# Second attention of a two-layer kernel: score banks 3 to 4, banks for first scores and turns 3 to 2

## The diff under test

AHEAD goes from 3 to 4, so the second scores take banks 0 to 3, and `A_BANKS` gives up bank 3, so all turns alternate between banks 6 and 7. The first row turn, R0, now falls to bank 6, and TensorE waits before it until VectorE has added the third accumulation pair, which lay in that bank. As ScalarE's copy of the last group's second output half stands after unit AHEAD - 1, it moves from the third unit of a group to the fourth.

```diff
-        AHEAD = 3
+        AHEAD = 4
...
-        A_BANKS = (3, 6, 7)
+        A_BANKS = (6, 7)
...
                     if pair == TT // 2 - 2:
+                        pe.wait_ge(x_add, TT // 2 - 1)
                         turn(("R", 0))
```

## What the kernel has to compute

```python
x = x + _L0_attn_ref(xn, ...) + _L0_ffn_ref(xn, ...)      # layer 0
xn = _layernorm(x, axis=-1)
# layer 1: 4 batches of 256 tokens in its setup, here x is (1, 1024, 256)
q = split_heads(x @ w_q); k = split_heads(x @ w_k); v = split_heads(x @ w_v)   # 16 heads of 16
scores = jnp.einsum('bhqd,bhkd->bhqk', q, k) * scale
scores = jnp.where(causal, scores, -jnp.inf)
probs = jax.nn.softmax(scores, axis=-1)
attn = jnp.einsum('bhqk,bhkd->bhqd', probs, v)
x = x + attn.reshape(b, s, D_MODEL) @ w_o + _L1_ffn_ref(xn, ...)
```

## Where the time went without the edit

| what | value |
| --- | --- |
| median of the runs | 742.59 us |
| the profiled execution's own time | 742.41 us |
| span of the profile | 740.7 us |
| PE busy | 690.4 us (93%) |
| DVE busy | 583.5 us (79%) |
| ACT busy | 377.5 us (51%) |
| POOL busy | 209.2 us (28%) |
| DVE reductions of first scores (L1302) | x192, 95.8 us, mean 550 ns |
| ACT exponentials of second scores (L1039) | x192, 81.4 us, mean 497 ns |
| first exponential to last, start times | 596.4 to 724.9 us |

### One profiled run, no edit

One profiled execution on the slowest core, in us unless ns is written; L12 is line 12 of the kernel. 1 busy time (PEld: TensorE's weight loads), 2 busy tenths in 40 slices (PEclk: granted clock), 3 DMA queues, 4 the chain that ended last, 5 costly groups with the idle time before them and its releaser, 6 DMA issues. The chain is left out here.

```text
span 740.7 us, 11661 instructions
## 1 busy us (share of the span) xinstructions
PE 690.4 (93%) x4316; PEld 505.9 (68%) x4320; DVE 583.5 (79%) x1086; ACT 377.5 (51%) x795; POOL 209.2 (28%) x232
## 2 busy tenths in 40 slices
PE   7999999899999899999899979999987989899896
PEld 4888878788888788888788757888754443333225
DVE  7669998889998689998899996459677968778403
ACT  2565554455553555553755534346531455566673
POOL 6124111362312133212321113817135711111120
PEclk9999999999999999999999999999999999999999
DMA  5200010100010100000000004400979200000001
GB/s 199 79 1 1 1 37 2 60 2 0 3 35 1 61 1 1 1 1 1 1 1 1 0 1 120 109 0 35 204 172 227 48 3 1 3 3 1 2 1 58
DMA packets 14104, 27.36 MB, mean 37 GB/s; under 512 B 1832, under 2 KB 6952, under 8 KB 13920
## 3 DMA queue, kind: packets, MB, share of 16 engines
q1 hardware_dynamic: 13616, 24.25, 12.5%
q0 software_dynamic: 432, 2.36, 1.5%
HBM read 24.66 MB, written 4.21 MB: 39 GB/s over the span
## 5 line engine op out<-in xcount | busy, mean ns | idle before, releaser
L930 ACT ACTIVATE pth<-ps 128x512 fp32r<-128x512 f32 x144 | 82.8, 597 | 90.8 <-PE ps L1532 69.9
L916 ACT ACTIVATE prob<-ps,nmin 128x128 f32<-128x128 f32 (+7 forms) x128 | 94.0, 742 | 47.9 <-DVE nmin L1165 47.4
L739 POOL CAST oh<-on 128x512 fp32r<-128x512 f32 x32 | 27.3, 854 | 312.5 <-DVE on L1185 312.5
L1124 DVE SCALAR_TENSOR_TENSOR w<-hit,lut_sb,w 128x576 f32<-128x576 bf16 x128 | 110.1, 860 | 1.5
L1302 DVE TENSOR_REDUCE low<-ps 128x1 f32<-128x512 f32 (+3 forms) x192 | 95.8, 550 | 19.0 <-PE ps L1415 18.8
L1176 DVE TENSOR_TENSOR ptl<-ps,pth 128x512 fp32r<-128x512 f32 x144 | 95.7, 682 | 15.2 <-ACT pth L930 15.0
L1039 ACT ACTIVATE pt<-ps 128x512 f32<-128x512 f32 (+3 forms) x192 | 81.4, 497 | 43.1 <-PE ps L1415 42.2
L1165 DVE TENSOR_REDUCE nmin<-ps 128x1 f32<-128x640 f32 (+6 forms) x88 | 88.8, 1018 | 11.7 <-PE ps L1415 11.4
L1532 PE MATMUL ps<-ident,prob 128*128 128x128 f32 x576 | 81.7, 274 | 2.6 <-DVE ptl L1176 2.3
L1532 PEld LDWEIGHTS ps<-ident,prob 128*128 128x128 f32 x576 | 66.2, 140 | 14.4 <-DVE ptl L1176 6.9
L1415 PE MATMUL ps<-qs,ks 99*128 99x512 bf16 (+3 forms) x192 | 58.7, 336 | 10.5 <-DMA qs<-rows 6.2
(11 more groups left out here) (219 smaller groups left out, 1567.7 us busy)
## 6 DMA issues: line engine op xcount, KB each, us to landing
qs<-scratch SPq DMA_DIRECT2D x24, 128.0 KB, 8.8
ks<-scratch SPq DMA_DIRECT2D x24, 128.0 KB, 10.0
wq_st<-wqk SPq DMA_DIRECT2D x4, 640.0 KB, 4.3
idx_st<-idx SPq DMA_DIRECT2D x4, 576.0 KB, 4.9
wo_st<-wo SPq DMA_DIRECT2D x4, 512.0 KB, 3.3
share<-shares SPq DMA_DIRECT2D x4, 512.0 KB, 6.8
acc<-x SPq DMA_DIRECT2D x2, 512.0 KB, 4.4
w_st<-w SPq DMA_DIRECT2D x1, 1024.0 KB, 6.2
```

What stands on the lines that cost most here:

```text
L739: pool.tensor_copy(oh[:, u % 2, :], on[:]).then_inc(osplit, 1)
L916: ins = act.activation(probabilities(i, h), unit_scores(i, h0)[:, k, :, :], ACT.Exp, scale=-1.0, bias=nmin[:, i % 2, h:h + 1], accum_out=s ...
L930: act.activation(pth[:, b % PT_RING, :], src, ACT.Copy).then_inc(tr_h, 1)
L1124: dve.scalar_tensor_tensor(out=piece, in0=hit[:, half, :], scalar=lut_sb[:, j:j + 1], in1=piece, op0=ALU.mult, op1=ALU.add).then_inc(s_pie ...
```

## Timing with the edit

The edit cost 1.4% of the run time.

The kernel takes 752.77 us (752.04 to 754.83), against 742.67 us (740.41 to 746.14) for the kernel before, four executions of each: a ratio of 1.0139, with a 95% interval of 1.0106 to 1.0173. That is 10.1 us slower. The profiled execution took 752.18 us.

What follows compares the result with a forecast made beforehand. TensorE, in program order, bounds most of the second attention, with VectorE's reductions on the chain where first scores are wide. 3 + 0.7 + 0.6 + 0.2 - 2.5 = 2.0 us takes 742.6 to 744.6 us, range 740.0 to 749.0.

Steps and rivals of the forecast that it cites:

- two turn banks cost 1 us a group, 3 us in all: First three groups: two products last VectorE 1.2 us, not 1.8, into a value product; TensorE then blocks; 3 us slower.
- 14 reductions back to back: Three stretches of wide first scores where the chain passes through VectorE: 14 reductions in 8.69 us, 0.62 us each.
- a fourth unit of second scores gives 2.5 us back in the last group: Last group: a fourth unit covers part of each long value product; 2.5 of ScalarE's 10.7 us of waits come back.
- the first row turn comes 0.7 us later: R0 follows the addition at 591.09 us, so the row copy and the scores awaiting its DMA come 0.7 us later.
- meeting the row DMA a unit earlier adds 0.6 us: Later groups' first scores meet their DMA wait a unit earlier: about 0.2 us more in each of three, 0.6 us.
- the tail adds 0.2 us: The turns of the tail add 0.2 us.
- The strongest other way: Two banks suffice for VectorE; deeper score queue removes TensorE's exponential waits, 1.2 us a group, near 739 us; no own chance.

## Afterwards

### Why the prediction was right in its sign and wrong in its size

**The main cause.** The change makes the kernel 10.1 us slower (752.77 against 742.67 us) because the turns have two PSUM banks instead of three. Turns are what TensorE does for the next head group beside the current one: mostly first scores, 48 products a group, each of which VectorE reduces before its bank is free again. With that part of the change alone the kernel took 757.87 instead of 743.85 us. TensorE works in program order: it is held at a turn until VectorE has reduced the turn before last, and behind the turn stand the second scores (the products whose exponentials ScalarE takes, one a unit) and the value products. In the trace TensorE's loads waited 61 times for a reduction instead of 19, VectorE waited 52 times for a product instead of 32, and the three groups with turns grew by 5.0, 5.0 and 3.3 us.

**That two turn banks cost 1 us a group, 3 us in all, because VectorE runs dry during a value product: the failed step.** The three groups took 13.3 us more, of which the clock explains at most 1.7 us (below). The 1 us had been worked out from no row. That VectorE would idle and TensorE be held at the next turn came true; when this happens was wrong. The prediction counted how long VectorE lasts through a value product with two queued products instead of three. With value products cut to 128 columns in all but the first key block the loss did not shrink: 750.07 us with the change, 734.77 us without.

What counts is the round of one bank: product, reduction, next product took 0.43 + 0.69 + 0.06 = 1.18 us. In half of the first scores a 512-wide and a narrower one alternate, so with two banks every wide one there takes the same bank. In one place of the first group the wide products start 1.17 and 1.18 us apart, where they started 0.56 and 0.81 us apart with three banks. Over that whole stretch, 8 of the 11 steps between wide reductions are 1.16 to 1.18 us in the first group's pass, and with the short value products 10 of 11. The stretches with wide and narrow in turn hold 7.1 us of the loss; the stretches ahead of them, with up to three turns in a unit, hold 5.9 us, up to 1.7 of it the clock's, and no run takes these apart. Where all first scores are wide the two banks share them, and the loss is 0.3 us. That is where the prediction had found VectorE on the chain, in 14 reductions back to back; they took 8.83 us instead of 8.69.

With reductions of half the columns a wide one took 0.42 us instead of 0.68, the wide products started 0.90 us apart, and the loss fell from 10.1 to 5.0 us (742.51 us with the change, 737.48 without). So the loss follows the round. How much of the loss the reduction and the hand-over between the two engines would each bear is not separated, and a plan that puts the wide first scores into different banks was not tried.

The Trainium skill, "PSUM — Partial Sum Buffer", Terms, has eight banks for each partition and one bank as the most that one product may fill; the bank numbers of this kernel agree, 0 to 7, all in use, which is why a bank for one ring must come from the other.

**That a fourth unit of second scores gives 2.5 us back in the last group: right in sign and near in size.** The last group took 24.52 us instead of 26.51, 2.0 us less, at a like clock (0.93 and 0.94). The waits it was taken from were read too wide, though: the window from 686 to 727 us holds 12 us of the third group, and in the last group alone ScalarE waited 5.7 us for scores and 1.7 us for outputs, not 8.3 and 2.4. After the change these are 4.2 and 1.6 us. The prediction gave the groups with turns nothing of this. There TensorE's waits for exponentials fell from 35 to 19. All in all the fourth unit is worth about 3.7 us by the ratios, with two turn banks in both kernels (1.0189 against 1.0139), with an uncertainty as large as itself.

**That the first row turn comes 0.7 us later: right.** VectorE's addition starts at 588.91 us and its copy of the rows at 590.41, 1.50 us later, where it was 0.80 us. It doesn't show in the start of the second attention, because the expert stage ahead of it ended 2.2 us earlier in this execution, with the same instructions. Starts between 592.9 and 596.9 us appear in the traces of all kernels here, so this is no gain of the change.

**That meeting the row DMA a unit earlier adds 0.6 us: right in size, as a wait.** The four waits of TensorE for the DMA that brings a group's extra rows went from 6.2 to 6.8 us. From 1.25 us behind the end of one of them, 1.78 us long, the granted clock was 0.50, 1.2 GHz, for 3.42 us (window, length, busy us, clock, DMA share, GB/s):

```profile
635.14:636.39 1.25, 1.25 (x7) 0.55 (x7) 0.61 (x2) 0.83 (x2) 0.00 (x0) 0.99 0.00 0
636.39:639.81 3.42, 3.42 (x12) 1.35 (x12) 2.35 (x4) 1.34 (x3) 0.64 (x1) 0.50 0.02 5
639.81:642.00 2.19, 2.10 (x14) 0.53 (x13) 1.18 (x2) 1.06 (x3) 0.00 (x0) 1.00 0.00 0
```

A stretch at half clock costs at most half of itself, 1.7 us. 512-column products started 0.43 us apart there (636.79 to 637.22 us). The Trainium skill, "TensorE: Matmul & The Clock Gate", the section "Wait — 56ns, not 53.3ns?", gives 426.7 ns from start to start for 512 columns at the lower clock, and this trace agrees.

**That the tail adds 0.2 us: nothing to be seen.** From the last exponential's start to the end the kernel took 15.70 us, where it took 15.80.

**The strongest other way, two banks being enough for VectorE, at 739 us: refuted.** The kernel with two turn banks and nothing else changed took 757.87 against 743.85 us. Its picture, a refill that hides behind the other bank's reduction, holds only where all first scores are wide.

### What to carry to other kernels

Before a bank is moved from one ring to another, work out the round of one bank (fill, wait, drain, wait) and set it against the time between its uses in program order, for the widest entries and for places where several stand together; with alternating wide and narrow entries, a ring of two gives all wide ones one bank, while with entries of one width nearly nothing was lost here. A blocked entry costs more than its own engines when the engine that fills it works in order, as everything behind it is held too. Busy shares of the ring's reader (here VectorE, busy for 71% to 80% of each group with turns) tell little of this; the number of mutual waits and the gap between starts in the timeline do.

### What the runs showed of the hardware that was not expected

TensorE's clock is not steady on this one core. Each trace has stretches at 0.50 granted clock in the second attention. Most begin within 2 us of the end of one of TensorE's waits of 1.5 to 2.9 us for the row DMA, but not behind every such wait: the kernel before has four of 1.1 to 1.9 us, and one stretch. They fall in different groups in different kernels: 0.88 over group 1 with two turn banks alone, 0.87 over group 2 with two banks and short value products, 0.95 over the first two groups with three banks and halved reductions, none over the first three groups of the kernel before. The last group has one in every kernel but the one with two turn banks alone. One group's length from one trace is therefore known only after its clock has been looked at. In the group with 0.88 it was 0.51 from 596.8 to 607.0 us, which costs up to 5.1 us.
